# A two-layer graph network on one core: order of ScalarE's work, place of one normalisation, and turn of one batch of end rows

### Which function is being tuned?

```python
edge_index = jnp.stack([src, dst])
h = jnp.maximum(_layernorm(x, axis=-1), 0.0)
x = x + gcn(gcn_relu(h))              # L0: twice  segment_sum((h @ W)[src], dst) + b
h = jnp.maximum(_layernorm(x, axis=-1), 0.0)
# L1: messages from h[dst], h[src], edge_attr; mean, min, max, std per dst;
#     three degree scalings, W_post, W_lin
x = x + pna(h, edge_attr_64)
# _layernorm: (x - mean) / sqrt(var + 1e-5)
```

### What does the change do?

Three edits. The last batch of end rows (batch 24, two groups, 8 gathers) moves from the batches gathered after the layers to those gathered between them, and the three `xdrow` buffers go round by a batch's place in that order and no longer by its number. In the steps of the two layers, the normalisation moves from VectorE (one instruction over all tiles) to ScalarE (one ReLU with a scale per tile). And ScalarE's order in a step becomes: node rows out of PSUM, normalise, square, root, hop rows out of PSUM.

```diff
-BETWEEN = (EB - 6, EB - 5)
-AFTER = (EB - 4, EB - 3, EB - 1)
+EARLY = EB - 6
+BETWEEN = (EB - 6, EB - 5, EB - 1)
+AFTER = (EB - 4, EB - 3)
 STARTING = EB - 2
+TURN = (*range(EARLY), *BETWEEN, *AFTER, STARTING)
+def ends_before(n):
+    at = TURN.index(n)
+    return sum(groups_in(TURN[t]) * TILES for t in range(at % 3, at, 3))
-        o_rows = [xdrow[n // 4][...] for n in range(O_N)]
+        o_rows = [xdrow[1 + n // 4][...] for n in range(O_N)]
             def save_ends(n):
-                m = groups_in(n) * TILES
-                hold(xd_gathered[n % 3], 256 * (n // 3) + 16 * m)
+                m, k = groups_in(n) * TILES, TURN.index(n) % 3
+                hold(xd_gathered[k], 16 * (ends_before(n) + m))
...
             def ends(n):
-                need(pool, xd_stored[n % 3], 16 * (n // 3))
+                at = TURN.index(n)
+                need(pool, xd_stored[at % 3], 16 * (at // 3))
...
+            def normal(I):                       # ScalarE
+                lo = 0 if I < G else TILES
+                act.wait_ge(recips, I + 1)
+                need(act, transposed, I - 1)
+                for t in range(lo, 2 * TILES):
+                    ins = A(h8[I % 2][:, t, :], xc[I % 2][:, t, :], ACT.Relu, scale=st[I % 2][:, 3, t:t + 1])
+                ins.then_inc(h_ready, 1)
...
             for I in range(STEPS + 3):           # ScalarE
-                if I < STEPS:
-                    square(I)
-                if 3 <= I < STEPS + 3:
+                if I == G + 2:
                     hop_rows(I - 3)
                 if 2 <= I < STEPS + 2:
                     evacuate(I - 2)
+                if 1 <= I <= STEPS:
+                    normal(I - 1)
                 if I < STEPS:
+                    square(I)
                     root(I)
+                if 3 <= I and I != G + 2:
+                    hop_rows(I - 3)
...
             def centred(I):                      # VectorE
-                need(dve, squared, I - 1)
+                need(dve, h_ready, I - 1)
-            def normal(I):
-                lo = 0 if I < G else TILES
-                dve.wait_ge(recips, I + 1)
-                need(dve, transposed, I - 1)
-                V.scalar_tensor_tensor(h8[I % 2][:, lo:, :], xc[I % 2][:, lo:, :], 0.0,
-                                       wide(st[I % 2][:, 3, lo:], 2 * TILES - lo), ALU.max, ALU.mult).then_inc(h_ready, 1)
             for I in range(STEPS + 3):           # VectorE
-                if 1 <= I <= STEPS:
-                    normal(I - 1)
...
             def final(j):
-                dve.wait_ge(xd_stored[0], 16 * len(range(0, EB, 3)))
                 dve.wait_ge(xd_stored[1], 16 * len(range(1, EB, 3)))
+                dve.wait_ge(xd_stored[2], 16 * len(range(2, EB, 3)))
```

More of the change, by code:

```diff
@@ L32 @@
 NXA, NXL = 12, 6
-BETWEEN = (EB - 6, EB - 5)
-AFTER = (EB - 4, EB - 3, EB - 1)
+EARLY = EB - 6
+BETWEEN = (EB - 6, EB - 5, EB - 1)
+AFTER = (EB - 4, EB - 3)
 STARTING = EB - 2
-EARLY = EB - 6
+TURN = (*range(EARLY), *BETWEEN, *AFTER, STARTING)
 XS_N, XD_N, XB_N, Y_N, X2_N, R2_N, O_N = 3, 4, 3, 12, 7, 6, 8
@@ L201, in gnn @@
         t0, t1, t2 = (a2(f"t{n}_3", [P, TILES, D]) for n in range(3))
-        o_rows = [xdrow[n // 4][:, TILES * (n % 4):TILES * (n % 4) + TILES, :] for n in range(O_N)]
+        o_rows = [xdrow[1 + n // 4][:, TILES * (n % 4):TILES * (n % 4) + TILES, :] for n in range(O_N)]
         a3 = Room(nc, max(a0.at, a1.at, a2.at), END)
@@ L370, in save_ends @@
             def save_ends(n):
-                m = groups_in(n) * TILES
-                hold(xd_gathered[n % 3], 256 * (n // 3) + 16 * m)
-                sp.dma_start(xdst_d[n * P:(n + 1) * P, 0:m * D], flat(xdrow[n % 3][:, 0:m, :])).then_inc(
-                    xd_stored[n % 3], 16)
+                m, k = groups_in(n) * TILES, TURN.index(n) % 3
+                hold(xd_gathered[k], 16 * (ends_before(n) + m))
+                sp.dma_start(xdst_d[n * P:(n + 1) * P, 0:m * D], flat(xdrow[k][:, 0:m, :])).then_inc(xd_stored[k], 16)
             for n in range(EARLY):
@@ L543, in ends @@
                     index = first_idx[:, BATCH * n + g, k:k + 1] if n < 2 else dst_i[:, k, BATCH * n + g:BATCH * n + g + 1]
-                    gather(xdrow[n % 3][:, t, :], x, index, xd_gathered[n % 3])
+                    gather(xdrow[at % 3][:, t, :], x, index, xd_gathered[at % 3])
             def sources(g):
```

### What did one profiled run look like?

How to read it: one execution, slowest core, us unless ns; L and a number is a source line. 1 busy time by engine, 2 the same in 40 slices (tenths; PEclk the granted TensorE clock), 3 DMA queues, 4 the chain that set the end, 5 groups by cost and what they waited for, 6 DMA issues and landing times.

```text
span 2656.6 us, 32546 instructions
## 1 busy us (share of the span) xinstructions
PE 2007.2 (76%) x8910; PEld 1534.5 (58%) x8910; DVE 1849.8 (70%) x4674; ACT 798.6 (30%) x2005; POOL 1974.9 (74%) x1969
## 2 busy tenths in 40 slices
PE   3997106888888858857888846888888888798886
PEld 1221105666666646646666634666767767676675
DVE  5998307878888846636666637777778778777774
ACT  0000412222222212212222214444444444444442
POOL 7777777777777777777766727777777777777775
PEclk9998555555555555555555557899999989999898
DMA  7312974444444445899945325444343444434320
GB/s 139 122 53 95 392 303 117 131 124 132 131 131 131 133 115 99 138 129 112 116 107 107 99 67 96 125 101 109 84 110 78 111 95 102 110 79 110 78 39 15
DMA packets 234254, 309.95 MB, mean 117 GB/s; under 512 B 118646, under 2 KB 161821, under 8 KB 234076
## 3 DMA queue, kind: packets, MB, share of 16 engines
q1 hardware_dynamic: 134144, 194.46, 22.2%
q0 software_dynamic: 62720, 61.82, 20.1%
q10 hardware_dynamic: 37212, 51.61, 5.7%
HBM read 194.23 MB, written 116.23 MB: 117 GB/s over the span
## 4 chain that ended last, share of the span: by engine, by line
POOL 47%; PE 18%; issue 18%; DVE 9%; DMA 4%; ACTq 1%; ACT 1%; POOLq 1%; SPq 0%; DVEq 0%
POOL XS L527 17%; POOL Y L527 14%; POOL out_dram L531 14%; PE ps L615 13%; DVE hot_hi L1000 5%; PE ps L698 4%; DVE hot_lo L999 2%; POOL xdrow L527 2%; DMA xl<-in_x_dram 2%; PE ps L700 1%; DMA xaug_d<-xa 1%; ACTq L831 1%; ACT xa L814 1%; DMA ei<-in_src_dram 1%; DMA xdst_d<-xdrow 0%
## 5 line engine op out<-in xcount | busy, mean ns | idle before, releaser
L527 POOL DMA_INDIRECT XS<-xaug_d,src_i x392 | 422.3, 1077 | 124.5 <-issue 124.5
L531 POOL DMA_INDIRECT out_dram<-xdrow,sidx_i x392 | 400.7, 1022 | 127.9 <-issue 117.7
L527 POOL DMA_INDIRECT XS<-hop,slots_i x392 | 378.5, 966 | 137.2 <-issue 109.4
L527 POOL DMA_INDIRECT Y<-hop,slots_i x392 | 388.8, 992 | 119.5 <-issue 119.5
L527 POOL DMA_INDIRECT xdrow<-in_x_dram,dst_i x360 | 351.7, 977 | 151.5 <-issue 109.1
L615 PE MATMUL ps<-w,S 65*128 65x64 f32 x1568 | 382.4, 423 | 27.0 <-DVE S L1180 27.0
L615 PEld LDWEIGHTS ps<-w,S 65*128 65x128 f32 x1568 | 385.5, 330 | 27.8 <-DVE S L1180 27.6
L1180 DVE TENSOR_TENSOR_SCAN S<-kp,S,ps 64x512 f32<-64x512 bf16 x194 | 246.0, 1268 | 90.3 <-issue 59.3
L615 PE MATMUL ps<-f_xn,r 128*128 128x192 f32 x784 | 258.9, 412 | 4.0 <-DVE t L1297 3.3
L615 PE MATMUL ps<-w_pair,dT 128*128 128x128 f32 x784 | 239.5, 461 | 0.0
L698 PE MATMUL ps<-ident,h 128*64 128x128 f32 x392 | 101.2, 413 | 180.8 <-issue 148.3
(11 more groups left out here) (229 smaller groups left out, 4037.6 us busy)
## 6 DMA issues: line engine op xcount, KB each, us to landing
xaug_d<-xa ACTq DMA_DIRECT2D x48, 520.0 KB, 10.3
XD<-in_x_dram SPq DMA_DIRECT2D x48, 512.0 KB, 5.7
hop<-zb SPq DMA_DIRECT2D x48, 512.0 KB, 3.4
out_dram<-XD SPq DMA_DIRECT2D x48, 512.0 KB, 6.4
masks<-masks_d SPq DMA_DIRECT2D x24, 1024.0 KB, 6.0
xl<-in_x_dram ACTq DMA_DIRECT2D x36, 512.0 KB, 8.8
xsrc_d<-XS SPq DMA_DIRECT2D x24, 520.0 KB, 6.1
XSb<-xsrc_d SPq DMA_DIRECT2D x24, 520.0 KB, 3.9
```

The source lines that it names most:

```text
L527: pool.indirect_dma_start(dest, None, table, bass.IndirectOffsetOnAxis(ap=index.bitcast(U32), axis=0)).then_inc(done, 16)
L531: pool.indirect_dma_start(table, bass.IndirectOffsetOnAxis(ap=index.bitcast(U32), axis=0), source, None, bounds_check=N - 1, oob_is_err=Fa ...
```

### What were the times without the change?

| what | value |
|---|---|
| time, median of 3 runs (lowest to highest) | 2658.18 us (2636.72 to 2662.37) |
| profiled execution: its own time, span | 2659.04 us, 2656.6 us |
| mean granted TensorE clock | 0.712 |
| busy: PE, VectorE, ScalarE, POOL | 76%, 70%, 30%, 74% |
| chain that ended last: POOL, PE, issue, DVE, DMA | 47%, 18%, 18%, 9%, 4% |
| source gathers (layer 1), 392 | 422.3 us busy, 1077 ns each; idle before them 124.5 us, all "issue" |
| hop gathers (layer 2), 392 | 378.5 us busy, 966 ns each; idle before them 137.2 us, of it "issue" 109.4 us |
| late gathers (third loop), 392 | 388.8 us busy; idle before them 119.5 us, all "issue" |
| scatters (third loop), 392 | 400.7 us busy; idle before them 127.9 us |

### Faster or slower?

Change in run time: -3.6%.

| | before | after |
|---|---|---|
| median | 2653.57 us (2636.72 to 2662.37) | 2554.95 us (2552.33 to 2557.15) |
| ratio, 95% interval | | 0.9635 [0.9584, 0.9687] |
| profiled execution, span | 2656.6 us | 2552.9 us |

The kernel became 3.6% faster, about 99 us. The prediction said 2589 us, with 2565 as its lowest; it had the direction and left out part of the gain. From the page of the kernel after: busy times, the chain that ended last, and POOL's groups (line, engine, operation, tiles, count | busy us, mean ns | idle before).

The account below looks back on a forecast made before the run. The prediction took POOL, issuing one gather after another, to bound the kernel nearly everywhere after set-up. Removing two waits, 27.5 + 42.0 = 69.5 us, gave 2589 us, with 2565 to 2620 in 8 of 10 cases.

Parts of the forecast that it names:

- VectorE's saved normalisation is off the path: In the first layer, taking the normalisation off VectorE was counted as no gain; no time was put on it.
- ScalarE's hop rows stood ahead of the node rows: Layer 2: with node rows first, TensorE's 0.90 us idle should go and its step fall from 5.58 to about 4.7.
- The waits for TensorE's transposes: Layer 2: POOL's hop gathers wait 27.5 us in small pieces for buffers TensorE frees by transposing; all 27.5 should go.
- The 42.0 us wait for the buffer of the last batch: Last end rows wait once for a buffer stored after the layer; with batch 24 moved, the 42.0 us should go.
- The ScalarE chain in layer 1: ScalarE's eight small instructions, four others and VectorE's sum between: some 4.7 us a step, under POOL's 5.6.
- The size of a ReLU: Layer 1: each of ScalarE's eight small instructions a step takes no more than 0.30 us, 2.4 us together.

### Why was the prediction right in direction and short in size?

The gain has two main causes of about equal size. One is ScalarE's order: two kernels that differ in it alone, both with the normalisation on VectorE and the batch moved, took 2640.45 and 2598.09 us, 42 us apart. The other, which the prediction missed, is the place of the normalisation: on VectorE it lengthens GpSimd's source gathers in layer 1, 1077 ns each before and 966 after, 43.6 us over the stretch. With that one part put back the kernel took 2598.09 us against 2554.95, with the gathers at 1072 ns. The move of the batch alone gave 0.3%.

- "VectorE's saved normalisation is off the path": this is the step that failed. As a dependence it was off the path, since VectorE had time to spare. But a gather is an instruction of GpSimd, and it was held while VectorE read two operands from SBUF: before, all 74 source gathers between 470 and 900 us that took over 0.97 us ended 0.81 us after such an instruction, and GpSimd was the path. The term was put at nothing and was worth 43 us. The profile before showed a sign of it: source gathers at 1077 ns and hop gathers at 966 in neighbouring rows. The prediction took the slower ones as given.
- ScalarE's hop rows stood ahead of the node rows, and moving them would make TensorE's step short enough: right. The step of layer 2 fell from 5.58 to 4.50 us (4.68 foreseen), and GpSimd sets the pace at 5.1 (497.6 us for the 98 steps' hop gathers).
- The waits for TensorE's transposes, 27.5 us: over-sized. They were 37 waits, each of which holds the 0.3 us that stands before every gather anyway, some 11 us. The hop stretch shrank by 17.8 us.
- The 42.0 us wait for the buffer of the last batch would go: it did (the stretch of ends after the layers fell by 52.1 us, 10.0 of them moved elsewhere). The reason given, that the batch now finds its buffer free, was wrong. With the batch's move alone the kernel before gained 0.3%, because POOL then waited 31.1 us for the last hop rows; with the batch alone put back the kernel after took 2558.69 us, and no such wait. The wait measured how late layer 2 ended behind POOL's gathers; ScalarE's new order, which shortens the step, removed it (it stayed away with the normalisation back on VectorE). With the shorter step, the gathers' lead of up to three batches, 12 steps, can absorb stalls of TensorE that before came on top.
- The ScalarE chain in layer 1 would stay under POOL's 5.6 us a step: right; near 700 us of the timeline after, a step's ReLUs start 4.49 us after those of the step before. The size of a ReLU, no more than 0.30 us, was too small: one takes 336 ns. But they overlap, and eight take 2.01 us together, less than the 2.4 foreseen. By the Trainium skill (ScalarE: Activation LUTs, What ACT_TABLE_LOAD costs) an activation of 64 elements with one pointer operand takes 186 + 93 + 53 = 332 ns, as an estimate, and back-to-back ones overlap by about 93. The trace agrees: 8 x 336 less 7 x 93 is 2037 ns, against 2.01 us measured.

In sum: foreseen 27.5 + 42.0 = 69.5 us; measured in the profiles 17.8 + 42.1 (52.1 less the 10.0 moved) + 43.6 = 103.5.

Why the normalisation on VectorE holds the gathers is settled in part. Its two SBUF inputs explain a small share only: added to the kernel after, an unread twin of it cost 40 us, an unread sum with one input in the same place 33 us, though no gather was ever held by the sum. What both take away is VectorE's pause before the sums of squares, where it waits for ScalarE (0.22 us in the mean in the kernel after, 0.07 with the sum at the end of the step). The same sum behind the scan, which also fills the pause, brought gathers of 1052 ns; at the end of the step, where the pause stays, 961.

In steps without a pause a gather can be held until the last of several two-input instructions ends (1.69 us, and up to 2.62 before). In steps with one, wherever in the step it stood, a gather was held by a single instruction at most. That this is not only a matter of when the gather starts is shown within one kernel, with the sum behind the centring and without its wait: of gathers that start 0.10 to 0.14 us before the first centring, 34 in steps without a pause took 1.67 to 1.69 us and 5 in steps with one 0.94 to 0.97. Before, such gathers took 2.28 and 2.29 us without a pause and 0.94 twice with one. A single instruction can still be a long one: with the batch's move alone on the kernel before, 22 of its 41 long gathers fell in steps with a pause, and they took 1.40 to 1.45 us, each held by the 0.68 us normalisation alone.

By what rule the two engines take turns, and so why a pause up to some two microseconds ahead of the two-input instructions matters, no run shows. Nor was the pause itself ever added by hand: every kernel without it had other work in its place.

### What carries over to other kernels?

Where GpSimd issues the gathers that set the pace, compare the mean time of one gather between stages before calling a VectorE instruction "off the path": if it differs, lay the long ones beside VectorE's timeline and see which instruction's end they follow. Adding VectorE work can cost or cost nothing by where it stands, here 33 us in one place and none in another, so try the place before moving the work to another engine. A long wait on a buffer may only stand for the end of the stage: ask what would be waited for next if it were gone, and take the constant pause (here 0.3 us) off each wait before adding them up.

### What was unexpected of the hardware?

- A plain gather takes 0.94 us, whatever it reads (source, hop and end rows alike). A held one ends 0.81 us after a two-input VectorE instruction, up to 2.62 us after its own start. In the kernel before, of gathers that started at the same point of VectorE's step (0.11 to 0.12 us before the first centring), two took 0.94 us where VectorE had paused earlier in the step, and two 2.28 and 2.29 where it had not.
- In layer 2 the scan now and then waits for the broadcast load of the keep mask (between 1000 and 1500 us such a load landed after 5.9 us in the median before and 9.8 after, the slowest after 45.2 and 46.1), and TensorE with it. The longest such stalls of TensorE between 1000 and 1500 us were 25.7 us before, 29.4 after and 44.7 in the kernel after with an unread sum added on VectorE behind the centring of layer 1, without a wait of its own:

```profile
PE ps L615 <- DVE S L1180: 27.0, 2, 25.7
```
```profile
PE ps L622 <- DVE S L1191: 42.1, 5, 29.4
```
```profile
PE ps L624 <- DVE S L1193: 75.7, 7, 44.7
```

Before, TensorE was the pace of the layer, and the stall came on top. After, the lead of POOL's gathers hides 29.4 us wholly. With 44.7 us the hop gathers took 510.5 us instead of 497.2, and 15.6 us of waiting stood at the end of the layer; with the sum one place later, behind the scan, TensorE's longest stall was 47.5 us and that wait 10.1. Why these loads are late at times was not tried.
